# Two states a chunk in the expert stage: the product with C on GpSimd, the product with B into PSUM

## The chip, the core and the metric

The kernel runs on one core of a Trainium2 chip. The metric is the time of one execution on the device in microseconds (us). The core has five engines that run their own instruction streams and meet at semaphores: TensorE (PE, matmuls, writes PSUM), VectorE (DVE), ScalarE (ACT), GpSimd (POOL, reaches SBUF only) and SyncE (SP, which issues all the DMAs here).

## The reference, cut to what matters

Two layers over `x` [4, 512, 512]. Each layer has a selective scan ("cross attention" in name) and a feed-forward part. The first layer's feed-forward part is a mixture of two experts of eight; the second layer's scan does not depend on it, since it reads `ctx_1024` only and is gated by `z` at its end. Its core, per batch row `b`, channel `e` (512 of them) and state `n` (16 of them):

```
dA = exp(d[..., None] * A)                    # d: delta, [b, e] at a time step
state = state * dA + (d * u)[..., None] * B[:, None, :]
y = einsum('bdn,bn->bd', state, C) + D * u
```

and the experts', for the two selected experts `k`:

```
h = gelu(einsum('nd,kdf->knf', x, w1s) + b1s)      # f: 2048 hidden
y = einsum('knf,kfd->knd', h, w2s) + b2s           # out = sum over k of rw * y
```

## The kernel before, in words

The program has four stages, each ended by a barrier of all engines (`end_phase`): the attention stage (first layer's scan, with both layers' projections beside it), the **expert stage**, a short gate stage, and the second feed-forward part. The change is in the expert stage, where the second layer's scan runs beside the experts' matmuls.

The expert stage is a loop of 16 **units** `w = 0..15`. A unit does two independent things. (1) A quarter (512 hidden columns) of one expert for half of the tokens (1024): on TensorE eight up groups (512 tokens by 128 hidden each, 12 matmuls: float32 split into a high and a low float16 part, three products, four blocks of the contraction) and eight down groups (128 tokens by 512 columns, 12 matmuls). ScalarE applies the gelu to each up group and writes its high part; VectorE writes the low part (`lo_hidden`), and adds each down group to `x_sb` (`evac`). The weights' high parts are ScalarE's (`split_hi`), the low parts VectorE's (`lo_weights`); w1 and w2 take turns in one staging buffer. (2) One scan unit: one batch row, 128 channels on the partitions, 16 states of 512 time steps each. ScalarE makes `dA` by exponentials, VectorE the product with B (`b_times`), the scan (`scan`, one instruction over all states of a chunk, since `dA` is zero at each state's first step) and the product with C (`times_c`); TensorE adds up the states of a chunk by transposing them into one PSUM bank (`sum_chunk`), after a first product that puts `D * u` there; ScalarE copies the bank out (`copy_y`).

Before, a **chunk** is four states (2048 columns a partition), so a unit has four; two buffers `st` and `dA` take turns, and the product with B, the scan and the product with C all work in place in `st`. The order on each engine is written by hand: VectorE's body lists the four chunks' three instructions each between the low parts and the evacuations, and TensorE's loop calls `sum_chunk` at four places. The up groups take turns in PSUM banks 0 to 3, the down groups in 4 to 6, and bank 7 takes the sums. The second bias of an expert (`b2`) is added to its eight token tiles in one block of eight VectorE instructions ahead of the expert's four units. GpSimd has one instruction a unit, delta times u (line 1737); it has no other work in this stage. In the attention stage the same scan of the first layer already runs with two states a chunk, the product with B made by TensorE in PSUM and the product with C by GpSimd (line 1686).

## Time and profile before

| | |
|---|---|
| time, median of 3 runs | 2130.95 us (2126.66 to 2132.68) |
| the profiled execution's own time | 2130.89 us, span 2129.1 us |
| TensorE, matmuls | 1910.1 us busy (90% of the span) |
| VectorE | 1551.5 us (73%) |
| ScalarE | 1054.3 us (50%) |
| GpSimd | 504.0 us (24%) |
| attention stage, expert stage, the rest | 0 to 700, 700 to 1566, 1566 to 2129 us of the span |

The time is that of the whole execution; the span runs from its first to its last instruction. Busy shares are averages over stages with different limits, so a stage is read by itself. Matmuls are pipelined: the recorded length of a group of matmuls holds the pipeline's end, and the distance from its start to the start of the next one is what it costs TensorE.

### The profile page before, as it was taken

How to read it: one execution, taken by the hardware profiler on the slowest of the kernel's cores; microseconds unless marked ns; L12 is line 12 of the kernel's file. 1: busy time of each engine (PE TensorE's matmuls, PEld its weight loads, DVE VectorE, ACT ScalarE, POOL GpSimd, SP SyncE). 2: the span in 40 equal slices, each digit the busy share in tenths (PEclk: the TensorE clock that was granted, in tenths of full speed). 3: DMA queues.
4: the chain of work that ended last, by engine and by line, in shares of the span. 5: the costliest groups of instructions: out<-in, count | busy, mean ns of one | idle time of the engine just before them, and what ended most of it. 6: DMA issues, size and time to landing. Idle time of an engine off the chain costs nothing.

```text
span 2129.1 us, 26428 instructions
## 1 busy us (share of the span) xinstructions
PE 1910.1 (90%) x10514; PEld 1147.9 (54%) x10514; DVE 1551.5 (73%) x1321; ACT 1054.3 (50%) x1428; POOL 504.0 (24%) x222
## 2 busy tenths in 40 slices
PE   3998997998887699989998999999946999999999
PEld 1777776777686355545554555455523444444444
DVE  3777866866865799999999999999975545433333
ACT  3786686685774355545554555455523223312222
POOL 1689578468583000010000000100000000000000
PEclk8999998999997799999999999999967999999999
DMA  4113214214112811151125111511122111121111
GB/s 162 63 48 133 86 43 159 93 36 151 61 36 65 330 55 55 56 217 55 55 97 215 55 55 50 222 55 55 45 84 79 60 42 38 59 99 60 60 59 39
DMA packets 92574, 185.69 MB, mean 87 GB/s; under 512 B 10994, under 2 KB 27634, under 8 KB 88370
## 3 DMA queue, kind: packets, MB, share of 16 engines
q1 hardware_dynamic: 92466, 184.20, 24.8%
q8 instruction: 74, 1.21, 0.2%
q14 instruction: 34, 0.28, 0.0%
HBM read 152.32 MB, written 31.85 MB: 87 GB/s over the span
## 4 chain that ended last, share of the span: by engine, by line
PE 39%; DVE 39%; issue 7%; ACT 7%; POOL 5%; DMA 2%; SPq 1%; DVEq 0%; ACTq 0%; POOLq 0%
PE ps L755 25%; DVE st L1494 12%; DVE st L1509 6%; DVE st L1500 6%; PE ps L650 5%; DVE st L1343 3%; POOL st L1686 3%; DVE pool L1528 2%; PE ps L670 2%; DVE x_sb L1536 2%; DVE pool L1515 2%; PE ps L576 1%; ACT pool L1173 1%; POOL bc L1677 1%; ACT dA L1023 1%
## 5 line engine op out<-in xcount | busy, mean ns | idle before, releaser
L755 PE MATMUL ps<-pool 128*128 128x512 f16 x3840 | 849.5, 380 | 47.5 <-DVE x_sb L1536 21.9
L755 PEld LDWEIGHTS ps<-pool 128*128 128x128 f16 x3840 | 374.6, 98 | 495.0 <-DVE x_sb L1536 31.1
L1686 POOL TENSOR_TENSOR st<-st,bc 128x1024 f32<-128x1024 f32 x128 | 315.9, 2472 | 173.2 <-DVE st L1343 172.8
L1343 DVE TENSOR_TENSOR_SCAN st<-dA,ps 128x1024 f32<-128x1024 f32 x128 | 291.5, 2280 | 83.5 <-PE ps L670 72.8
L650 PEld LDWEIGHTS ps<-bc,x_sb 128*128 128x128 f32 x2048 | 260.2, 203 | 65.8 <-issue 48.0
L1494 DVE TENSOR_TENSOR_SCAN st<-dA,st 128x2048 f32<-128x2048 f32 x64 | 283.5, 4430 | 1.7
L650 PE MATMUL ps<-bc,x_sb 128*128 128x128 f32 x2048 | 271.8, 289 | 10.3 <-DVE st L1343 9.1
L1141 ACT ACTIVATE dA<-pt,negA 128x511 f32<-128x511 f32 x256 | 161.8, 709 | 194.0 <-DVE st L1494 182.1
L1737 POOL TENSOR_TENSOR pt<-pt 128x512 f32<-128x512 f32 x16 | 49.0, 3065 | 766.4 <-DMA pt<-prep 766.4
L1023 ACT ACTIVATE dA<-x_sb,negA 128x511 f32<-128x511 f32 x256 | 170.0, 713 | 82.6 <-DVE st L1343 82.2
L1162 ACT ACTIVATE pool<-ps,b1s 128x512 f32<-128x512 f32 x128 | 87.7, 686 | 190.1 <-DVE pool L1528 176.8
L1641 DVE SCALAR_TENSOR_TENSOR pool<-ps,bc 128x512 f32<-128x512 f32 x64 | 44.2, 691 | 186.4 <-ACT bc L1244 186.4
L755 PE MATMUL ps<-bc,pool 128*128 128x512 f16 x768 | 176.2, 379 | 1.8 <-DVEq L255 1.8
L755 PE MATMUL ps<-bc 128*128 128x512 f16 x768 | 176.2, 379 | 0.0
L1244 ACT ACTIVATE bc<-ps 128x512 f32<-128x512 f32 x64 | 38.2, 597 | 275.4 <-PE ps L755 275.3
L1500 DVE TENSOR_TENSOR st<-st,bc 128x2048 f32<-128x2048 f32 x64 | 146.7, 2292 | 0.0
L1509 DVE TENSOR_TENSOR st<-pt,bc 128x2048 f32<-128x2048 f32 x64 | 146.0, 2282 | 0.2
L775 PE MATMUL ps<-ident,st 128*128 128x128 f32 x1024 | 125.0, 276 | 17.4 <-DVE st L1500 17.3
L670 PE MATMUL ps<-ident,st 128*128 128x128 f32 x1024 | 134.5, 275 | 0.0
L775 PEld LDWEIGHTS ps<-ident,st 128*128 128x128 f32 x1024 | 115.4, 142 | 32.5 <-DVE st L1500 26.9
L755 PEld LDWEIGHTS ps<-bc 128*128 128x128 f16 x768 | 75.2, 98 | 90.6
L755 PEld LDWEIGHTS ps<-bc,pool 128*128 128x128 f16 x768 | 75.1, 98 | 89.9 <-issue 2.2
(143 smaller groups left out, 2006.8 us busy)
## 6 DMA issues: line engine op xcount, KB each, us to landing
pool<-in_w SPq DMA_DIRECT2D x33, 1024.0 KB, 5.4
bc<-bc SPq DMA_DIRECT2D x32, 1024.0 KB, 10.2
bc<-bc SPq DMA_DIRECT2D x32, 512.0 KB, 4.3
...
```

The source lines that it names most:

```text
L650: last = mm(bank[2 * (m % 2) + n][:, k * P:k * P + P], qT[:, u % ET, k, :], diagB[:, NS * c + n, k, :], start=True, stop=True)
L670: last = mm(bk[:, k * P:k * P + P], h0[:, m % NH, n, k * P:k * P + P], ident[:, :], is_transpose=True, start=False, stop=True, skip_group_ ...
L755: ins = mm(out, wt[a], tok[b], start=(first and m == 0), stop=(last_k and m == 2))
L775: last = mm(bank[7][:, t * P:t * P + P], st[:, c % 2, n, t * P:t * P + P], ident[:, :], is_transpose=True, start=False, stop=True, skip_gr ...
L1023: last = A(dA0[:, m % ND, n, 1:], delta0[:, et, 1:], ACT.Exp, scale=negA[0][:, et, NS * c + n:NS * c + n + 1])
L1141: last = A(dA[:, slot, n, 1:], delta, ACT.Exp, scale=negA[l][:, et, CH * c + n:CH * c + n + 1])
L1162: A(h32[:, f % 2], bank[f][:, :], ACT.Gelu_apprx_tanh, bias=b1s[:, k * FT + f:k * FT + f + 1], scale=1 / (S_X * S_W)).then_inc(h_full, 1)
L1343: V.tensor_tensor_scan(flat(h0[:, m % NH]), flat(dA0[:, m % ND]), ps[:, o:o + 2 * L], 0.0, ALU.mult, ALU.add).then_inc(scan_done, 1)
L1494: V.tensor_tensor_scan(flat(st[:, s]), flat(dA[:, s]), flat(st[:, s]), 0.0, ALU.mult, ALU.add).then_inc(dA_free[s], 1)
L1500: V.tensor_tensor(st[:, s], st[:, s], bc[:, 1, CH * c:CH * c + CH, :], ALU.mult).then_inc(p_ready[s], 1)
L1509: V.tensor_tensor(st[:, s], pt[:, et % 2, 2:3, :].to_broadcast([P, CH, L]), bc[:, 0, CH * c:CH * c + CH, :], ALU.mult).then_inc(bx_ready[s ...
L1686: G.tensor_tensor(h0[:, m % NH, :, :], h0[:, m % NH, :, :], cb0[:, NS * c:NS * c + NS, :], ALU.mult).then_inc(c_done, 1)
```

## The change

A chunk is now two states (1024 columns), so a unit has eight chunks, `c = 0..7`, counted through the stage by `m`; in the texts a *step* is what VectorE does for one of them. The product with B is written by VectorE into PSUM banks 6 and 7 (`bx1`), from where the scan reads it; the scan writes one of three buffers `h1`; the product with C is done on GpSimd in place there (`times_c1`), with delta times u (`q1`) between the fifth and the sixth product of the unit before. `dA1` has four buffers. TensorE's sums follow every second group, two chunks behind (`sums_after`). As banks 6 and 7 are taken, the up groups have banks 0 and 1, the down groups 2 to 4, and the sums bank 5; an up group waits for the gelu two groups back, no longer four. The addition of `b2` is spread over the units, two token tiles in each. The eight exponentials of a unit that ScalarE did ahead of the high part of w2 move behind the high part of w1 of the unit before, with the other eight.

```diff
-    dA = sb("dA", [P, 2, CH, L])
-    st = sb("st", [P, 2, CH, L])
+    sc = sb("sc", [P, 16 * L])
...
+    dA1 = v(sc, 0, ND1 * NS * L, "p (s n t) -> p s n t", s=ND1, n=NS)
+    b2b = v(sc, ND1 * NS * L, 2 * L, "p (s t) -> p s t", s=2)
+    h1 = v(sc, (ND1 + 1) * NS * L, NH1 * NS * L, "p (s n t) -> p s n t", s=NH1, n=NS)
...
+    BANK_DOWN, BANK_Y, BANK_BX = 2, 5, 6
+    bx1 = v(ps, 512 * BANK_BX, NS * L, "p (n t) -> p n t", n=NS)
...
         def sum_chunk(m):
...
+            u, c = m // NCH, m % NCH
+            bk = bank[BANK_Y]
             if c == 0:
                 if u:
...
-            pe.wait_ge(p_ready[c % 2], m // 2 + 1 + CR_TWO)
-            for n in range(CH):
+            pe.wait_ge(c1_done, m + 1)
+            for n in range(1 if c in PAIRED else NS):
                 for t in range(TT):
-                    last = mm(bank[7][:, t * P:t * P + P], st[:, c % 2, n, t * P:t * P + P], ident[:, :],
+                    last = mm(bk[:, t * P:t * P + P], h1[:, m % NH1, n, t * P:t * P + P], ident[:, :],
                               is_transpose=True, start=False, stop=True, skip_group_check=True)
-            last.then_inc(st_free[c % 2], 1)
+            last.then_inc(sum1_done, 1)
+
+        def sums_after(p):
+
+
+            if p % 2 and p // 2 - SUM_LAG + NCH * w >= 0:
+                sum_chunk(p // 2 - SUM_LAG + NCH * w)
...
-                            pe.wait_ge(h_full, 8 * w + 4 * g + f - 4 + 1 + CR_HID)
+                            n = FT * g + f
+                            pe.wait_ge(h_full, 8 * w + n - 2 + 1 + CR_HID)
                             for kd in range(KD):
-                                last = mm3(bank[f][:, :], [w1g[:, a, kd, f * P:f * P + P] for a in range(2)],
+                                last = mm3(bank[n % 2][:, :], [w1g[:, a, kd, f * P:f * P + P] for a in range(2)],
                                            [xT[:, a, kd, g * L:g * L + L] for a in range(2)], kd == 0, kd == KD - 1)
                             last.then_inc(up_done, 1)
...
+                            sums_after(n)
...
+                            sums_after(2 * FT + n)
+        for m in range(STEPS - SUM_LAG, STEPS):
+            sum_chunk(m)
...
+        def exps(m):
+            u, c = m // NCH, m % NCH
             if c == 0:
-                act.wait_ge(pt_in1[et % 2], 16 * (2 * b + et // 2) + 16)
-            act.wait_ge(dA_free[s], m + CR_ONE)
-            exp4(s, pt[:, et % 2, 1, 1:], 1, et, c).then_inc(dA_ready[s], 1)
+                act.wait_ge(pt_in1[u % 2], 16 * (u // 2) + 16)
+            if m >= ND1:
+                act.wait_ge(scan1_done, m - ND1 + 1)
+            for n in range(NS):
+                last = A(dA1[:, m % ND1, n, 1:], pt[:, u % 2, 1, 1:], ACT.Exp, scale=negA[1][:, u % ET, NS * c + n:NS * c + n + 1])
+            last.then_inc(dA1_done, 1)
...
-                exps(j, k, 0)
-                exps(j, k, 1)
                 split_hi(w2_in, 16 * w + 16, w2g[:, 0], stage, down_done, 8 * w + CR_DOWN, w2_hi)
...
-                exps(j, k, 2)
-                exps(j, k, 3)
+                for c in range(NCH * w + ND1, min(NCH * w + ND1 + NCH, STEPS)):
+                    exps(c)
...
+        def b_times(m):
+
+
+            u, c = m // NCH, m % NCH
             if c == 0:
-                dve.wait_ge(q1_ready, ET * b + et + 1)
-            if et == 0:
-                dve.wait_ge(bc_in[c], 32 * b + 32)
-            dve.wait_ge(st_free[s], m + CR_ST)
-            V.tensor_tensor(st[:, s], pt[:, et % 2, 2:3, :].to_broadcast([P, CH, L]), bc[:, 0, CH * c:CH * c + CH, :],
-                            ALU.mult).then_inc(bx_ready[s], 1)
+                dve.wait_ge(q1_ready, u + 1)
+            if u % ET == 0:
+                dve.wait_ge(bc_in[c // 2], 32 * (u // ET) + 32)
+            if m:
+                dve.wait_ge(scan1_done, m)
+            V.tensor_tensor(bx1, pt[:, u % 2, 2:3, :].to_broadcast([P, NS, L]), bc[:, 0, NS * c:NS * c + NS, :], ALU.mult).then_inc(bx1_done, 1)
+
+        def scan(m):
+            dve.wait_ge(dA1_done, m + 1)
+            dve.wait_ge(bx1_done, m + 1)
+            if m >= NH1:
+                dve.wait_ge(sum1_done, m - NH1 + 1)
+            V.tensor_tensor_scan(flat(h1[:, m % NH1]), flat(dA1[:, m % ND1]), flat(bx1), 0.0, ALU.mult, ALU.add).then_inc(scan1_done, 1)
...
+                def add_b2(w, t):
+
+
+                    dve.wait_ge(b2_in, 16 * j + 16)
+                    dve.wait_ge(evac_done, 8 * w + CR_EV)
+                    xt = x_sb[:, HTILES * (1 - hf) + t, :]
+                    V.scalar_tensor_tensor(out=xt, in0=b2b[:, i], scalar=cf(t, cbias), in1=xt, op0=ALU.mult, op1=ALU.add).then_inc(b2_used, 1)
 
...
+                    for c in range(NCH):
+                        m = NCH * w + c
+                        b_times(m)
+                        if c < FT:
+                            if c == 0:
+                                lo_weights(w2_hi, w + 1, w2g, w2_lo)
+                            for f in ((2 * c - 1, 2 * c) if c else (0,)):
+                                lo_hidden(w, f // FT, f % FT)
+                            if c in (1, 3):
+                                add_b2(w, 2 * k + c // 2)
+                        if c == FT:
+                            dve.wait_ge(b2_used, 2 * w + 2)
+                            lo_hidden(w, 1, FT - 1)
+                            lo_weights(w1_hi, w + 2, w1g, w1_lo)
+                        scan(m)
+                        if c >= FT:
+                            evac(w, 2 * (c - FT))
+                            if c < NCH - 1:
+                                evac(w, 2 * (c - FT) + 1)
+                    evac(w, 2 * FT - 1)
         end_phase(dve, 2)
...
-        for u in range(NB * ET):
+        def q1(u):
             gp.wait_ge(pt_in1[u % 2], 16 * (u // 2) + 16)
             G.tensor_tensor(pt[:, u % 2, 2, :], pt[:, u % 2, 1, :], pt[:, u % 2, 0, :], ALU.mult).then_inc(q1_ready, 1)
+
+        def times_c1(m):
+            u, c = m // NCH, m % NCH
+            if u % ET == 0:
+                gp.wait_ge(bc_in[c // 2], 32 * (u // ET) + 32)
+            gp.wait_ge(scan1_done, m + 1)
+            h = h1[:, m % NH1, :, :]
+            ins = G.tensor_tensor(h, h, bc[:, 1, NS * c:NS * c + NS, :], ALU.mult)
+            if c in PAIRED:
+                own.link(ins)
+                ins = G.tensor_tensor(h1[:, m % NH1, 0, :], h1[:, m % NH1, 0, :], h1[:, m % NH1, 1, :], ALU.add)
+            ins.then_inc(c1_done, 1)
+
+        q1(0)
+        for m in range(STEPS):
+            times_c1(m)
+            if m % NCH == 4 and m // NCH + 1 < NB * ET:
+                q1(m // NCH + 1)
```

On VectorE, at the start of the second unit, these rows stand there before (L1509 is the product with B, L1494 the scan, L1500 the product with C, L1528 a low part, L1515 the low part of the weights; what an instruction waits for is in brackets):

```order
L1509 TENSOR_TENSOR st<-pt,bc 128x2048 [waits st_free0,q1_ready]
L1494 SCALAR_TENSOR_TENSOR st<-dA,st 128x2048 [waits bx_ready0,dA_ready0]
L1528 SCALAR_TENSOR_TENSOR pool<-pool 128x512 [waits hid_hi]
L1500 TENSOR_TENSOR st<-st,bc 128x2048 [waits dA_free0]
L1528 SCALAR_TENSOR_TENSOR pool<-pool 128x512 [waits hid_hi]
L1515 SCALAR_TENSOR_TENSOR pool<-pool 128x2048 [waits w2_hi]
L1528 SCALAR_TENSOR_TENSOR pool<-pool 128x512 [waits hid_hi]
L1509 TENSOR_TENSOR st<-pt,bc 128x2048 [waits st_free1]
L1528 SCALAR_TENSOR_TENSOR pool<-pool 128x512 [waits hid_hi]
L1494 SCALAR_TENSOR_TENSOR st<-dA,st 128x2048 [waits bx_ready1,dA_ready1]
L1528 SCALAR_TENSOR_TENSOR pool<-pool 128x512 [waits hid_hi]
```

And in the changed program, from the same place on (L1506 is the product with B into PSUM, L1513 the scan, L1518 the weights, L1531 a low part, L1548 a row of the second bias):

```order
L1506 TENSOR_TENSOR ps<-pt,bc 128x1024 [waits scan1_done,q1_ready]
L1518 SCALAR_TENSOR_TENSOR pool<-pool 128x2048 [waits w2_hi]
L1531 SCALAR_TENSOR_TENSOR pool<-pool 128x512 [waits hid_hi]
L1513 SCALAR_TENSOR_TENSOR sc<-sc,ps 128x1024 [waits sum1_done,bx1_done,dA1_done]
L1506 TENSOR_TENSOR ps<-pt,bc 128x1024 [waits scan1_done]
L1531 SCALAR_TENSOR_TENSOR pool<-pool 128x512 [waits hid_hi] x2
L1548 SCALAR_TENSOR_TENSOR x_sb<-sc,cbias,x_sb 128x512 [waits evac_done,b2_in]
L1513 SCALAR_TENSOR_TENSOR sc<-sc,ps 128x1024 [waits sum1_done,bx1_done,dA1_done]
L1506 TENSOR_TENSOR ps<-pt,bc 128x1024 [waits scan1_done]
L1531 SCALAR_TENSOR_TENSOR pool<-pool 128x512 [waits hid_hi] x2
L1513 SCALAR_TENSOR_TENSOR sc<-sc,ps 128x1024 [waits sum1_done,bx1_done,dA1_done]
```

The products with C have gone, each product with B now waits for the scan in front of it, and the low parts stand between a product with B and its scan.

On VectorE in the second half of a unit, where the down groups are evacuated (L1536), before:

```order
L1515 SCALAR_TENSOR_TENSOR pool<-pool 128x2048 [waits w1_hi]
L1536 SCALAR_TENSOR_TENSOR x_sb<-ps,coef,x_sb 128x512 [waits evac_done,down_done]
L1509 TENSOR_TENSOR st<-pt,bc 128x2048 [waits st_free0]
L1536 SCALAR_TENSOR_TENSOR x_sb<-ps,coef,x_sb 128x512 [waits evac_done,down_done]
L1494 SCALAR_TENSOR_TENSOR st<-dA,st 128x2048 [waits bx_ready0,dA_ready0]
L1536 SCALAR_TENSOR_TENSOR x_sb<-ps,coef,x_sb 128x512 [waits evac_done,down_done]
L1500 TENSOR_TENSOR st<-st,bc 128x2048 [waits dA_free0]
L1536 SCALAR_TENSOR_TENSOR x_sb<-ps,coef,x_sb 128x512 [waits evac_done,down_done]
L1509 TENSOR_TENSOR st<-pt,bc 128x2048 [waits st_free1]
L1536 SCALAR_TENSOR_TENSOR x_sb<-ps,coef,x_sb 128x512 [waits evac_done,down_done]
L1494 SCALAR_TENSOR_TENSOR st<-dA,st 128x2048 [waits bx_ready1,dA_ready1]
L1536 SCALAR_TENSOR_TENSOR x_sb<-ps,coef,x_sb 128x512 [waits evac_done,down_done]
```

And in the changed program (L1539 is the evacuation):

```order
L1518 SCALAR_TENSOR_TENSOR pool<-pool 128x2048 [waits w1_hi]
L1513 SCALAR_TENSOR_TENSOR sc<-sc,ps 128x1024 [waits sum1_done,bx1_done,dA1_done]
L1539 SCALAR_TENSOR_TENSOR x_sb<-ps,coef,x_sb 128x512 [waits evac_done,down_done] x2
L1506 TENSOR_TENSOR ps<-pt,bc 128x1024 [waits scan1_done]
L1513 SCALAR_TENSOR_TENSOR sc<-sc,ps 128x1024 [waits sum1_done,bx1_done,dA1_done]
L1539 SCALAR_TENSOR_TENSOR x_sb<-ps,coef,x_sb 128x512 [waits evac_done,down_done] x2
L1506 TENSOR_TENSOR ps<-pt,bc 128x1024 [waits scan1_done]
L1513 SCALAR_TENSOR_TENSOR sc<-sc,ps 128x1024 [waits sum1_done,bx1_done,dA1_done]
L1539 SCALAR_TENSOR_TENSOR x_sb<-ps,coef,x_sb 128x512 [waits evac_done,down_done] x2
```

Two evacuations stand behind each scan, and the next product with B behind them.

On TensorE at the start of the second unit before (L755 are the matmuls of the up groups, L775 the sum of a chunk):

```order
L755 MATMUL ps<-pool 128x512 [waits h_full,w1_lo]
L755 MATMUL ps<-pool 128x512 x11
L755 MATMUL ps<-pool 128x512 [waits h_full]
L755 MATMUL ps<-pool 128x512 x11
L775 MATMUL ps<-ident,st 128x128 [waits p_ready1]
L775 MATMUL ps<-ident,st 128x128 x15
L755 MATMUL ps<-pool 128x512 [waits h_full]
L755 MATMUL ps<-pool 128x512 x11
L755 MATMUL ps<-pool 128x512 [waits h_full]
L755 MATMUL ps<-pool 128x512 x11
L755 MATMUL ps<-pool 128x512 [waits h_full]
L755 MATMUL ps<-pool 128x512 x11
```

And in the changed program (L761 the matmuls, L782 the sum):

```order
L761 MATMUL ps<-pool 128x512 [waits h_full,w1_lo]
L761 MATMUL ps<-pool 128x512 x11
L761 MATMUL ps<-pool 128x512 [waits h_full]
L761 MATMUL ps<-pool 128x512 x11
L782 MATMUL ps<-ident,sc 128x128 [waits c1_done]
L782 MATMUL ps<-ident,sc 128x128 x7
L761 MATMUL ps<-pool 128x512 [waits h_full]
L761 MATMUL ps<-pool 128x512 x11
L761 MATMUL ps<-pool 128x512 [waits h_full]
L761 MATMUL ps<-pool 128x512 x11
L782 MATMUL ps<-ident,sc 128x128 [waits c1_done]
L782 MATMUL ps<-ident,sc 128x128 x7
```

A sum of eight transposes follows every two groups, where one of sixteen stood behind two, and the next one only behind six more.

## Rows read from the trace of the kernel before

The columns of the timeline are: start in us, busy us, engine, line, operation, output<-input, shape, count, and in brackets the idle time before it and what ended it.

**Rows 1.** Windows view, expert stage: busy us (instructions) by engine, granted clock, DMA.
```profile
700.00:1566.00 866.00, 804.67 (x4224) 428.09 (x4224) 828.86 (x513) 436.89 (x593) 49.04 (x16) 0.98 0.28 101
```

**Rows 2.** Groups by line and form, whole span, as in the page's part 5.
```profile
L1686 POOL TENSOR_TENSOR st<-st,bc 128x1024 f32<-128x1024 f32 x128 | 315.9, 2472 | 173.2 <-DVE st L1343 172.8
...
L1343 DVE TENSOR_TENSOR_SCAN st<-dA,ps 128x1024 f32<-128x1024 f32 x128 | 291.5, 2280 | 83.5 <-PE ps L670 72.8 <-ACT dA L1023 8.3 <-PE ps L650 2.1
...
L1494 DVE TENSOR_TENSOR_SCAN st<-dA,st 128x2048 f32<-128x2048 f32 x64 | 283.5, 4430 | 1.7
...
L1500 DVE TENSOR_TENSOR st<-st,bc 128x2048 f32<-128x2048 f32 x64 | 146.7, 2292 | 0.0
...
L1509 DVE TENSOR_TENSOR st<-pt,bc 128x2048 f32<-128x2048 f32 x64 | 146.0, 2282 | 0.2
...
L1536 DVE SCALAR_TENSOR_TENSOR x_sb<-ps,coef,x_sb 128x512 f32<-128x512 f32 x128 | 94.5, 738 | 0.0
...
L1528 DVE SCALAR_TENSOR_TENSOR pool<-pool 128x512 f16<-128x512 f32 x128 | 93.5, 740 | 14.4 <-ACT pool L1167 14.4
...
L1515 DVE SCALAR_TENSOR_TENSOR pool<-pool 128x2048 f16<-128x2048 f32 x33 | 75.5, 2288 | 10.9 <-ACT pool L1173 10.9
...
L1545 DVE SCALAR_TENSOR_TENSOR x_sb<-pool,cbias,x_sb 128x512 f32<-128x512 f32 x32 | 22.6, 775 | 8.3 <-DMA pool<-in_b 8.0
```

**Rows 3.** Timeline, VectorE: first scan of the second and last unit.
```profile
773.41 4.42 DVE L1494 TENSOR_TENSOR_SCAN st<-dA,st 128x2048 f32<-128x2048 f32 x1
...
1513.92 4.42 DVE L1494 TENSOR_TENSOR_SCAN st<-dA,st 128x2048 f32<-128x2048 f32 x1
```

**Rows 4.** Timeline, TensorE in the seventh unit: start, busy us, line.
```profile
1036.68 13.11 PE L755 MATMUL ps<-pool 128*128 128x512 f16 x60
...
1049.63 1.05 PE L770 MATMUL ps<-yt,pt 128*128 128x128 f32 x8
...
1050.52 1.91 PE L775 MATMUL ps<-ident,st 128*128 128x128 f32 x16
```

**Rows 5.** Timeline, attention stage: GpSimd's product beside VectorE's scan.
```profile
258.61 2.37 POOL L1686 TENSOR_TENSOR st<-st,bc 128x1024 f32<-128x1024 f32 x1 [2.54 <-DVE st L1343]
...
259.09 2.28 DVE L1343 TENSOR_TENSOR_SCAN st<-dA,ps 128x1024 f32<-128x1024 f32 x1
```

**Rows 6.** Timeline, attention stage: a scan's end, both engines' next instruction.
```profile
577.08 2.29 DVE L1343 TENSOR_TENSOR_SCAN st<-dA,ps 128x1024 f32<-128x1024 f32 x1
...
579.29 1.20 DVE L1297 TENSOR_TENSOR pt<-x_sb,pool 128x1024 f32<-128x1024 f32 x1
...
579.45 3.25 POOL L1686 TENSOR_TENSOR st<-st,bc 128x1024 f32<-128x1024 f32 x1 [5.86 <-DVE st L1343]
```

**Rows 7.** Timeline, attention stage: VectorE behind a waiting GpSimd product.
```profile
504.65 3.32 POOL L1686 TENSOR_TENSOR st<-st,bc 128x1024 f32<-128x1024 f32 x1
...
505.80 3.25 DVE L1293 TENSOR_TENSOR x_sb<-x_sb,pt 128x1024 f32<-128x1024 f32 x1
```

**Rows 8.** Timeline, expert stage: ScalarE's hand-offs to TensorE and VectorE.
```profile
722.00 1.91 ACT L1173 ACTIVATE pool<-pool 128x2048 f16<-128x2048 f32 x1 [2.65 <-DMA pool<-in_w]
...
725.23 0.69 ACT L1162 ACTIVATE pool<-ps,b1s 128x512 f32<-128x512 f32 x1
...
725.97 7.94 PE L755 MATMUL ps<-pool 128*128 128x512 f16 x36 [0.29 <-ACT pool L1162]
...
726.67 0.69 DVE L1528 SCALAR_TENSOR_TENSOR pool<-pool 128x512 f16<-128x512 f32 x1 [0.38 <-ACT pool L1167]
...
1021.38 2.56 ACT L1141 ACTIVATE dA<-pt,negA 128x511 f32<-128x511 f32 x4 [3.95 <-DVE st L1494]
```

**Rows 9.** Timeline: TensorE's first matmuls, a sum after a wait, the last copy.
```profile
712.30 13.37 PE L755 MATMUL ps<-pool 128*128 128x512 f16 x48 [19.69 <-DMA pool<-xT]
...
1562.08 3.68 PE L775 MATMUL ps<-ident,st 128*128 128x128 f32 x16 [5.79 <-DVE st L1500]
...
1565.79 0.60 ACT L1180 ACTIVATE yt<-ps 128x512 f32<-128x512 f32 x1 [21.17 <-PE ps L775]
```

More of the change, by code:

```diff
@@ L24 @@
 ND, NH = 3, 4
+ND1, NH1 = 4, 3
 KC = DC // P
@@ L218, in build @@
     bc_in = [sem(f"bc_in{c}") for c in range(NC)]
-    dA_ready = two("dA_ready")
-    dA_free = two("dA_free")
-    bx_ready = two("bx_ready")
-    p_ready = two("p_ready")
-    st_free = two("st_free")
+    dA1_done, bx1_done, scan1_done, c1_done, sum1_done = (sem(n) for n in ("dA1_done", "bx1_done", "scan1_done", "c1_done", "sum1_done"))
+    dA1_zero = sem("dA1_zero")
     diag_ready = sem("diag_ready")
@@ L804, in _ @@
                             for f in range(FT):
-                                last = mm3(bank[4 + n % 3][:, :], [hT[:, a, g, f, t * P:t * P + P] for a in range(2)],
+                                last = mm3(bank[BANK_DOWN + n % 3][:, :], [hT[:, a, g, f, t * P:t * P + P] for a in range(2)],
                                            [w2g[:, a, f, :] for a in range(2)], f == 0, f == FT - 1)
                             last.then_inc(down_done, 1)
-                            if n == 1:
-                                sum_chunk(4 * w + 1)
-                            if n == 6:
-                                sum_chunk(4 * w + 2)
-        sum_chunk(NC * NB * ET - 1)
+                            sums_after(2 * FT + n)
+        for m in range(STEPS - SUM_LAG, STEPS):
+            sum_chunk(m)
         end_phase(pe, 2)
@@ L1136, in _ @@
         end_phase(act, 1)
-        def exp4(slot, delta, l, et, c):
-            for n in range(CH):
-                last = A(dA[:, slot, n, 1:], delta, ACT.Exp, scale=negA[l][:, et, CH * c + n:CH * c + n + 1])
-            return last
         def std(stats, done, n):
@@ L1175, in copy_y @@
         def copy_y(u):
-            act.wait_ge(st_free[1], 2 * u + 2 + CR_ST)
+            act.wait_ge(sum1_done, NCH * u + NCH)
             if u:
                 act.wait_ge(y1_out, 16 * u)
-            A(y1s, bank[7][:, :], ACT.Copy).then_inc(y_out_ready, 1)
+            A(y1s, bank[BANK_Y][:, :], ACT.Copy).then_inc(y_out_ready, 1)
         split_hi(w1_in, 16, w1g[:, 0], stage, up_done, CR_UP, w1_hi)
+        act.wait_ge(dA1_zero, 1)
+        for c in range(ND1):
+            exps(c)
         for j in range(NB):
@@ L1539, in _ @@
                 if j == 0:
                     dve.wait_ge(x_back, 32)
-                dve.wait_ge(b2_in, 16 * j + 16)
-                dve.wait_ge(evac_done, 32 * j + CR_EV)
-                for t in range(HTILES):
-                    xt = x_sb[:, HTILES * (1 - hf) + t, :]
-                    ins = V.scalar_tensor_tensor(out=xt, in0=b2b, scalar=cf(t, cbias), in1=xt, op0=ALU.mult, op1=ALU.add)
-                ins.then_inc(b2_used, 1)
-                dve.wait_ge(b2_used, j + 1 + CR_ONE)
                 for k in range(NG):
@@ L1549, in _ @@
                     w = 4 * j + k
-                    b_times(j, k, 0)
-                    scan(j, k, 0)
-                    lo_hidden(w, 0, 0)
-                    times_c(j, k, 0)
-                    lo_hidden(w, 0, 1)
-                    lo_weights(w2_hi, w + 1, w2g, w2_lo)
-                    lo_hidden(w, 0, 2)
-                    b_times(j, k, 1)
-                    lo_hidden(w, 0, 3)
-                    scan(j, k, 1)
-                    lo_hidden(w, 1, 0)
-                    times_c(j, k, 1)
@@ L1562, in _ @@
-                    lo_hidden(w, 1, 1)
-                    lo_hidden(w, 1, 2)
-                    lo_hidden(w, 1, 3)
-                    evac(w, 0)
-                    lo_weights(w1_hi, w + 2, w1g, w1_lo)
-                    evac(w, 1)
-                    b_times(j, k, 2)
-                    evac(w, 2)
-                    scan(j, k, 2)
-                    evac(w, 3)
-                    times_c(j, k, 2)
-                    evac(w, 4)
-                    b_times(j, k, 3)
-                    evac(w, 5)
```

62 lines of the change are left out of this document (21 added, 41 removed).

## The prediction

> **What bounds the kernel now.** I read the stages first, then the groups by line, then the order of time inside a unit. The expert stage (700 to 1566 us) is 866 us of the span; VectorE is busy 829 of them and TensorE 805 [rows 1]. The change touches only this stage. It has 16 units (16 pairs of a scan unit and a quarter of an expert), and the first scans of the second and the last unit stand 740.5 us and 14 units apart [rows 3]: **52.9 us a unit**, the four blocks of the second bias spread over it. VectorE has no gap there to speak of: the columns of idle time before its groups are near zero, and a unit holds four scans of 4.43, four products with C of 2.29, four with B of 2.28, eight low parts (lo_hidden) of 0.74, eight evacuations of 0.74 and two of the weights of 2.29 [rows 2]. So VectorE bounds it, but TensorE is close. Sixty matmuls start 12.95 us before the next group, so 0.216 each (the recorded length is 0.16 longer, the pipeline's end); the D product takes 0.89, sixteen transposes 1.91 - 0.16 = 1.75, so eight take 0.87 [rows 4]. A unit is 192 matmuls, one D product and 64 transposes, before and after: 41.4 + 0.9 + 7.0 = **49.3 us**. More than 3.6 us a unit can't be won while the granted clock stays at its upper level, 2.4 GHz, as it does through nearly all of this stage (0.98 on average) [rows 1].
>
> **The change on VectorE.** Products with C go (9.2 us a unit). Eight scans of 2.28 with the second operand in PSUM replace four of 4.43 (stage 1 has just this form) [rows 2]: 18.2 for 17.7. Eight products with B of half the size: one with two operands in SBUF and 1024 columns takes 1.20 [rows 6], so 9.6 for 9.1. That this one writes PSUM no row shows; below stands half of 2.28, 1.14, above 1.20 plus what a scan pays with an operand in PSUM (2.28 - 4.43/2 = 0.07), so 1.27. I take 1.20, its nearest row; four of them lie on the path below, so the ends are 0.3 us a unit either way. With low parts, evacuations, weights and 1.55 of bias rows, the work falls from 54 to 46 us a unit, below TensorE's. That isn't the new time, since GpSimd now has eight products with C of 2.37 a unit beside it, and the two share something.
>
> **What the port does.** GpSimd's product of this form takes 2.37 beside a scan, which keeps its 2.28 [rows 5]: a scan with one operand in PSUM doesn't disturb it. With two operands in SBUF it is otherwise: the VectorE product at 579.29 runs its 1.20 us; GpSimd's, at 579.45, 0.08 after the scan it waits for, takes 3.25, so it stood still until 580.49 and then took 2.21 [rows 6]. The other way round, a GpSimd product that ends at 507.97 makes VectorE's at 505.80 take 3.25: it ends 1.08 after GpSimd, and it lost the port by a wait of 0.04 on its own predecessor, GpSimd standing in line [rows 7]. The Trainium skill has it so ("SBUF — State Buffer", Who interferes with whom): the pair of ports is an exclusive lock, and who starts first holds it for the whole instruction; these rows agree.
>
> **A unit after, step by step.** Instructions that don't wait start 0.08 before the recorded end of the one in front (577.08 + 2.29 against 579.29) [rows 6], so a pitch is the length less 0.08: product with B 1.12, low part 0.61 (undisturbed it takes 0.69 [rows 8]), bias row 0.70, weights 2.21 [rows 2]. I count from the end of a unit's last scan.
> - *Start of the next unit.* ScalarE now has the last two exponentials after this scan, then the high part of w2, a table load and the first gelu. 0.09 + 1.32 for the exponentials, then 3.97 from the high part's start (722.00) to the matmul released by the gelu (725.97) [rows 8]: 5.38. Up-matmul group 2 waits for it, as there are two PSUM banks for these groups instead of four.
> - *TensorE to the end of group 6:* five groups of twelve matmuls, 12.95, the sums of two chunks 1.74 and D 0.89: 15.58. Here TensorE, not VectorE, sets the pace: VectorE needs 4.6 to 5.4 us a step and TensorE 6.05 (two groups and one sum).
> - *Group 6 to its low part:* 0.16 + 1.44 (gelu start to low part) [rows 8] = 1.60. It is then 22.56. VectorE gets there earlier: low part 0 follows the first gelu by 1.44 and ends at 6.8, scan 0 at 9.0, step 1 takes 5.35 (product with B, two low parts, a bias row, scan), step 2 4.65, and low part 5 ends at 20.8. GpSimd, in line since scan 2, takes the port in the gap and holds it to 23.0: 0.4 more.
> - *VectorE through steps 3 and 4:* low part 0.61, bias row 0.70, scan 2.28, product with B 0.03 + 1.12, low part 0.61, weights 2.21, scan 2.28: 9.84. At the scan's end the product with B starts 0.03 later and GpSimd 0.08 later, so VectorE has the port; GpSimd's product then falls under the next scan.
> - *Steps 5 to 7:* behind each scan stand two evacuations (one operand in PSUM), 1.3 us, in which GpSimd takes the port. So each step is 0.08 + 2.36 for GpSimd, 1.08 for the product with B, 0.03 + 2.28 for the scan: 5.83, three times 17.49. TensorE's 6.05 a step doesn't stop it over three steps.
>
> Sum: 5.38 + 15.58 + 1.60 + 0.4 + 9.84 + 17.49 = **50.3 us a unit**, 1.0 over TensorE's own 49.3.
>
> **What else moves, at no cost.** Sums lag two chunks behind their scan; the scan's new wait for the sum three chunks back is over some 5 us early on this walk, the sum's for GpSimd 3 us and more. Delta times u (one GpSimd instruction a unit, now between its fifth and sixth product) runs under a scan; without that cover it costs its half-size share of 2.37, 1.2 us a unit at most. The loads of pt and bc now wait for sums and GpSimd's products; they are needed some 25 us and more later, behind them in SP's queue stand the w1 loads and y1 stores, which have as long. Should one be late, GpSimd's queue stands at its delta times u, and then the product with B of the next unit.
>
> **The whole stage.** The first unit starts as before, at the w2 load: matmul at 725.97 [rows 8]. But TensorE then has done two groups instead of four, and idles some 5 us. A wait of 5.79 was enough to make sixteen transposes take 3.68 instead of 1.91, and the first 48 matmuls, after a long wait, took 13.37 instead of 10.37 [rows 9]: I add 3 us. Then 15 x 50.3 = 754.5, less 0.9 (a sum that the first unit lacks), 44.9 to the last scan, and 4.2 for GpSimd's last product, its sum and the copy of y: 725.97 + 3 + 754.5 - 0.9 + 44.9 + 4.2 = 1531.7. Before, this copy ended at 1566.39 [rows 9]. So **35 us less**. The profiled execution took 2130.89, as the median of the runs, 2130.95: **2096 us**.
>
> **The rivals.**
> 1. *GpSimd gets the port first after every scan.* The margin is 0.05 us, and the product with B now waits for its own scan, which stage 1's doesn't; a VectorE instruction with such a wait did lose the port, though to a GpSimd that stood in line already [rows 7]. Then every step is 5.83, plus 10.6 of low parts, bias rows and weights that lie between product and scan: 57.2 us a unit, 15 x 6.9 = 104 us more than my sum: 2200, slower than before. It decides from the point where GpSimd's instruction asks for the port ahead of VectorE's. Against it: VectorE's product held the port in the one race shown [rows 6]. The Trainium skill speaks for it ("Perfetto Trace Analysis", Optimizing Scalar/DVE Operations): as these two engines share a read port, moving work between them might not help.
> 2. *Only some of it.* GpSimd wins the race behind step 3 alone, which has no slack: 2.3 us a unit, 2130. Or the product with B costs 0.3 more in PSUM: four times a unit, 1.2, so 2114.
> 3. *TensorE bounds it outright.* If the gap at group 6 and the start of the unit are shorter than I count, a unit is 49.3: 15 us less, and without the cold start 3 more: 2078.
>
> **How the numbers follow.** My walk 0.58 (its own range 2083 to 2110), rival 3 0.10, rival 2 0.16, rival 1 0.13, something not seen 0.03. 2076 to 2132 leaves out rival 1 and the odd ends. A measurement here can't tell 0.3%, 6.4 us, from no change: faster 0.80 (the walk, rival 3, most of rival 2), same 0.06, slower 0.14.
>
> **What would show it.** The step from unit to unit near 50.3; GpSimd's products 2.4 us in steps 4 to 7 and over 3 in the steps before; VectorE's products with B near 1.2 in the first half and over 2 behind the evacuations; TensorE waiting under 1 us a unit, ahead of up-group 2 and of the down groups. Products with B of over 3 us in the first half, with GpSimd starting at once, are rival 1; a product with B of 1.5 undisturbed is rival 2's second half. Long waits of TensorE for sums would be a mistake of mine.

## The result: 2199 us, slower, and the profile after

The changed kernel takes **2199.34 us** (median of 4 runs, 2197.76 to 2201.3), beside 2130.53 for the kernel before: 1.0325 times the time, 95% interval 1.0308 to 1.0343. I had forecast 2096. The profiled execution took 2199.22, its span 2197.4.

The windows view of the expert stage (columns as in [rows 1]) and the groups by line (as in [rows 2]):

```profile
700.00:1634.00 934.00, 829.99 (x4224) 439.91 (x4224) 900.86 (x577) 439.35 (x592) 401.66 (x144) 0.94 0.26 93
```
```profile
L761 PE MATMUL ps<-pool 128*128 128x512 f16 x3072 | 723.7, 394 | 113.3 <-DVE x_sb L1539 86.8 <-DMA pool<-xT 19.7 <-ACT pool L1168 6.8
L1739 POOL TENSOR_TENSOR sc<-sc,bc 128x1024 f32<-128x1024 f32 x128 | 368.3, 2878 | 517.3 <-DVE sc L1513 517.3
...
L1506 DVE TENSOR_TENSOR ps<-pt,bc 128x1024 f32<-128x1024 f32 x128 | 226.9, 1772 | 18.3 <-DMA bc<-bc 14.9
L1531 DVE SCALAR_TENSOR_TENSOR pool<-pool 128x512 f16<-128x512 f32 x128 | 222.1, 1764 | 4.2 <-ACT pool L1173 3.7
```

The stage is 68 us longer (934 for 866 [rows 1]) and VectorE is busy 901 us of it: the work that left it has come back as standing. The low parts (L1531) take 1764 ns where they took 740 [rows 2], 128 x 1.02 = 131 us in all, with the same shape. GpSimd's products (L1739) take 2878, which is neither 2.37 nor 3.4 but a mixture. TensorE waits 86.8 us for evacuations (L1539), once in each of the 16 units.

VectorE and GpSimd in step 1 of a unit, and then in step 5 (timeline):

```profile
1067.27 2.28 DVE L1513 TENSOR_TENSOR_SCAN sc<-sc,ps 128x1024 f32<-128x1024 f32 x1
1069.59 1.23 DVE L1506 TENSOR_TENSOR ps<-pt,bc 128x1024 f32<-128x1024 f32 x1
1070.73 3.44 DVE L1531 SCALAR_TENSOR_TENSOR pool<-pool 128x512 f16<-128x512 f32 x2
...
1097.48 2.27 DVE L1513 TENSOR_TENSOR_SCAN sc<-sc,ps 128x1024 f32<-128x1024 f32 x1
1099.68 1.38 DVE L1539 SCALAR_TENSOR_TENSOR x_sb<-ps,coef,x_sb 128x512 f32<-128x512 f32 x2
1100.98 2.30 DVE L1506 TENSOR_TENSOR ps<-pt,bc 128x1024 f32<-128x1024 f32 x1
...
1069.63 3.39 POOL L1739 TENSOR_TENSOR sc<-sc,bc 128x1024 f32<-128x1024 f32 x1 [6.43 <-DVE sc L1513]
...
1099.84 2.36 POOL L1739 TENSOR_TENSOR sc<-sc,bc 128x1024 f32<-128x1024 f32 x1 [5.02 <-DVE sc L1513]
```

At the scan's end VectorE's product with B starts 0.04 ahead of GpSimd's product and runs its 1.23 us undisturbed, as in [rows 6]. GpSimd's ends at 1073.02; less its own 2.2 it began at 1070.82, where the product with B ends. So GpSimd goes next and not VectorE: two low parts take 3.44 where they take 1.28. In step 5 GpSimd runs beside two evacuations, and the product with B waits for it.

What TensorE sees (timeline, third down group):

```profile
1100.46 4.37 PE L761 MATMUL ps<-pool 128*128 128x512 f16 x12 [4.60 <-DVE x_sb L1539]
1104.66 1.04 PE L782 MATMUL ps<-ident,sc 128*128 128x128 f32 x8
```

Here it waits 4.60 us for the first evacuation (4.6 to 6.0 in the other units), and its next twelve matmuls take 4.37 where twelve take 2.75 (4.1 to 5.3 in the others). The granted clock is 0.50 in the first 2 us of that stretch (1100.4 to 1102.4), the 1.2 GHz level, 0.67 in the next 2, and 1.00 again from 1104.6 to 1108. From scan 0 to scan 4 of this unit pass 30.2 us (1067.27 to 1097.48), from there to the next scan 0 (1124.00) 26.5: 56.7 a unit (57.0 on average over 14 units), where 50.3 were forecast and 52.9 stood before.

### The profile page after: what moved, and what is told of

It is laid out like the page before. It is cut to its first block and busy times, and to the rows that moved or that the text cites. A ratio compares the mean times of both kernels' runs of the same rounds, so it can differ in the third digit from the quotient of the medians.

```text
span 2197.4 us, 26764 instructions
## 1 busy us (share of the span) xinstructions
PE 1932.6 (88%) x10514; PEld 1157.6 (53%) x10514; DVE 1623.4 (74%) x1385; ACT 1057.9 (48%) x1428; POOL 856.8 (39%) x350
## 5 line engine op out<-in xcount | busy, mean ns | idle before, releaser
L761 PE MATMUL ps<-pool 128*128 128x512 f16 x3840 | 890.8, 391 | 113.3 <-DVE x_sb L1539 86.8
L761 PEld LDWEIGHTS ps<-pool 128*128 128x128 f16 x3840 | 383.0, 100 | 567.5 <-DVE x_sb L1539 94.6
L1739 POOL TENSOR_TENSOR sc<-sc,bc 128x1024 f32<-128x1024 f32 x128 | 368.3, 2878 | 517.3 <-DVE sc L1513 517.3
L1679 POOL TENSOR_TENSOR sc<-sc,bc 128x1024 f32<-128x1024 f32 x128 | 316.1, 2474 | 170.9 <-DVE sc L1349 170.5
L1349 DVE TENSOR_TENSOR_SCAN sc<-sc,ps 128x1024 f32<-128x1024 f32 x128 | 291.5, 2281 | 80.3 <-PE ps L676 70.3
L1513 DVE TENSOR_TENSOR_SCAN sc<-sc,ps 128x1024 f32<-128x1024 f32 x128 | 291.8, 2279 | 4.6 <-issue 0.4
L1160 ACT ACTIVATE sc<-pt,negA 128x511 f32<-128x511 f32 x256 | 165.1, 710 | 255.1 <-DVE sc L1513 227.5
L1506 DVE TENSOR_TENSOR ps<-pt,bc 128x1024 f32<-128x1024 f32 x128 | 226.9, 1772 | 18.3 <-DMA bc<-bc 14.9
L1531 DVE SCALAR_TENSOR_TENSOR pool<-pool 128x512 f16<-128x512 f32 x128 | 222.1, 1764 | 4.2 <-ACT pool L1173 3.7
L1032 ACT ACTIVATE sc<-x_sb,negA 128x511 f32<-128x511 f32 x256 | 169.9, 713 | 81.3 <-DVE sc L1349 81.0
L761 PE MATMUL ps<-bc,pool 128*128 128x512 f16 x768 | 176.2, 379 | 1.8 <-DVEq L255 1.8
L761 PE MATMUL ps<-bc 128*128 128x512 f16 x768 | 176.2, 379 | 0.0
L676 PE MATMUL ps<-ident,sc 128*128 128x128 f32 x1024 | 134.2, 275 | 0.0
L782 PE MATMUL ps<-ident,sc 128*128 128x128 f32 x1024 | 133.3, 274 | 0.1
L782 PEld LDWEIGHTS ps<-ident,sc 128*128 128x128 f32 x1024 | 120.4, 142 | 23.5 <-issue 3.0
L761 PEld LDWEIGHTS ps<-bc 128*128 128x128 f16 x768 | 75.1, 98 | 90.6
L761 PEld LDWEIGHTS ps<-bc,pool 128*128 128x128 f16 x768 | 75.0, 98 | 89.9 <-issue 2.2
```

Of the source, the lines that this page charges most:

```text
L676: last = mm(bk[:, k * P:k * P + P], h0[:, m % NH, n, k * P:k * P + P], ident[:, :], is_transpose=True, start=False, stop=True, skip_group_ ...
L761: ins = mm(out, wt[a], tok[b], start=(first and m == 0), stop=(last_k and m == 2))
L782: last = mm(bk[:, t * P:t * P + P], h1[:, m % NH1, n, t * P:t * P + P], ident[:, :], is_transpose=True, start=False, stop=True, skip_group ...
L1032: last = A(dA0[:, m % ND, n, 1:], delta0[:, et, 1:], ACT.Exp, scale=negA[0][:, et, NS * c + n:NS * c + n + 1])
L1160: last = A(dA1[:, m % ND1, n, 1:], pt[:, u % 2, 1, 1:], ACT.Exp, scale=negA[1][:, u % ET, NS * c + n:NS * c + n + 1])
L1349: V.tensor_tensor_scan(flat(h0[:, m % NH]), flat(dA0[:, m % ND]), ps[:, o:o + 2 * L], 0.0, ALU.mult, ALU.add).then_inc(scan_done, 1)
```

## Experiments

Theory 1, from which I started: a waiting GpSimd gets the port behind a VectorE instruction that writes PSUM, as the product with B now does, so order can mend it. I took it from a place of the kernel before at which GpSimd stood through several VectorE instructions that write SBUF (at the end of this document). Theory 2: it gets it at the end of any. Theory 3: not the port but TensorE's closer coupling makes the unit longer. The unit is the mean distance from the first scan of a unit to that of the next, over the 14 units of [rows 3]; the ratio is to the kernel before, run beside it.

| run | us | ratio, 95% interval | unit, us |
|---|---|---|---|
| the change | 2199.3 | 1.0325 (1.0308 to 1.0343) | 57.0 |
| e1 low parts first | 2204.3 | 1.0332 (1.0314 to 1.0349) | 57.0 |
| e2 product with B early | 2209.8 | 1.0356 (1.0339 to 1.0374) | 57.5 |
| e3 C on one column | 2077.0 | one run | 49.3 |
| e6 C on VectorE | 2143.3 | 1.0057 (1.0042 to 1.0073) | 53.4 |
| e7 under the scan, steps 0 to 3 | 2098.2 | 0.9834 (0.9818 to 0.9850) | 50.3 |
| e4 under the scan, steps 0 to 6 | 2080.7 | 0.9758 (0.9745 to 0.9771) | 49.5 |
| e5 as e4, w1's low part later | 2078.7 | 0.9749 (0.9736 to 0.9763) | 49.3 |

**m1, the port by itself.** A kernel of its own with ten cells like this one:

```
scan (one operand in PSUM)      -> releases GpSimd's product and X
X, then low parts with no gap   (VectorE)
product 128x1024                (GpSimd)
```

> This kernel holds none of the reference's computation: it measures the port alone. In each cell a scan with one operand in PSUM releases at once a GpSimd product of 128x1024 (two SBUF operands, about 2.2 us of its own) and a row of VectorE instructions with no gap between them: a first one X, which has the port 0.05 us ahead, and then others that read two SBUF operands (low parts of 128x512, 0.69 each). Cells by X: A product into PSUM, B the same product into SBUF, C a low part into SBUF, D product into PSUM and a product behind it, E two products into SBUF, F a low part into PSUM, G two low parts into SBUF, then the product into PSUM, then a low part of 1024, H a scan from SBUF, I two products into PSUM, J an instruction with one operand in PSUM.
> Theory 1 (a waiting GpSimd gets the port at the end of a VectorE instruction that writes PSUM, and of a scan, but not between instructions that write SBUF): GpSimd's product takes 1.1 + 2.2 = 3.3 in A, D, F and I, 4.4 in H, 2.4 in J; but in B it waits for the product and four low parts (3.5 + 2.2 = 5.7), in C for four low parts (2.4 + 2.2 = 4.6), in E for two products and a low part (1.1 + 1.1 + 1.1 + 2.2 = 5.5), in G for two low parts and the product (2.3 + 2.2 = 4.5).
> Theory 2 (a waiting GpSimd gets the port at the end of any VectorE instruction): 3.3 in A, B, D, E, F and I, 2.8 in C and G, 4.4 in H, 2.4 in J, and VectorE's second instruction is 2.2 longer in every cell but J's.

Cells A, C and J, VectorE and GpSimd (timeline; each cell's four repetitions lie within 0.1 us):

```profile
19.57 1.23 DVE L73 TENSOR_TENSOR ps<-a,fx 128x1024 f32<-128x1024 f32 x1
19.71 3.28 POOL L49 TENSOR_TENSOR gA<-gA,e 128x1024 f32<-128x1024 f32 x1 [8.26 <-DVE hs L93]
20.71 4.63 DVE L69 SCALAR_TENSOR_TENSOR l<-a,fx 128x512 f16<-128x512 f32 x4
...
35.83 4.64 DVE L69 SCALAR_TENSOR_TENSOR l<-a,fx 128x512 f16<-128x512 f32 x4
35.87 2.84 POOL L49 TENSOR_TENSOR gC<-gC,e 128x1024 f32<-128x1024 f32 x1 [4.76 <-DVE hs L93]
...
92.14 1.23 DVE L77 SCALAR_TENSOR_TENSOR sx<-ps,fx 128x1024 f32<-128x1024 f32 x1
92.19 2.34 POOL L49 TENSOR_TENSOR gJ<-gJ,e 128x1024 f32<-128x1024 f32 x1 [4.62 <-DVE hs L93]
```

GpSimd's product takes 3.3 to 3.4 in A, B, D, E, F and I, 2.8 in C and G, 4.4 in H, 2.3 in J: theory 2 in every cell. Where X writes is the same to it (B as A), and behind one low part it goes ahead of the second (C). **Theory 1 falls.**

**e1, low parts first**, in steps 1, 2 and 4:

```diff
-b_times(m); low parts; bias row; scan(m)
+low parts; bias row; b_times(m); scan(m)
```

> Only the order changes: in steps 1, 2 and 4 of a unit the low parts, the bias row and the low part of w1 stand ahead of the product with B, which then has the scan (one operand in PSUM) right behind it.
> Theory 1 (the port goes to a waiting GpSimd behind an instruction that writes PSUM, not between two that write SBUF): in these steps GpSimd waits through the low parts and the product and then runs under the scan; VectorE's low parts are back at 0.69. Three of the four losses of 2.2 us go, the one of step 3 stays and lies in a wait for TensorE anyway: 50.3 to 52 us a unit, 15 units by 5 us less: 2096 to 2125.
> Theory 2 (at the end of any VectorE instruction): the loss only moves to the second low part; 56.7 us a unit, 2199, no change.
> Theory 3 (not the port but TensorE's closer coupling, two banks for up groups and the sums two chunks behind, makes the unit 56.7): no change, 2199.

2204.3, and 57.0 us a unit as in the change: theory 1 falls in the kernel too. Step 2 (timeline of VectorE, then GpSimd):

```profile
1080.00 3.43 DVE L1531 SCALAR_TENSOR_TENSOR pool<-pool 128x512 f16<-128x512 f32 x2
1083.35 1.22 DVE L1506 TENSOR_TENSOR ps<-pt,bc 128x1024 f32<-128x1024 f32 x1
...
1080.16 2.71 POOL L1742 TENSOR_TENSOR sc<-sc,bc 128x1024 f32<-128x1024 f32 x1 [5.17 <-DVE sc L1513]
```

The two low parts take 3.43 again, GpSimd now going in between them.

**e2, product with B early**, in the second half:

```diff
-scan(m); evac; evac; b_times(m + 1)
+scan(m); b_times(m + 1); evac; evac
```

> Only the order changes: in the second half of a unit (steps 5 to 7) the product with B stands directly behind the scan before it, ahead of the two evacuations. GpSimd then waits 1.1 us for it and runs under the evacuations and the next scan, which have an operand in PSUM.
> All theories of the port: a step of VectorE falls from 5.9 (2.36 GpSimd, 1.1 product, 2.3 scan) to 1.1 + 1.3 + 2.3 = 4.7, three times 1.2 = 3.6 us a unit less, as long as TensorE's evacuations don't wait longer; TensorE needs 6.05 for two groups and a sum, so the step can't go under that over the long run. Theory 1 or 2 (VectorE's chain bounds the unit): 53 us a unit, 15 x 3.6 = 54 us less, 2145; if TensorE's pace holds the second half, nothing comes of it, 2199. Theory 3 (TensorE's coupling bounds): 2199.

2209.8: no faster, if anything slower (1.0356 for 1.0325). VectorE's step did fall to 4.8 (1099.92 to 1104.69), and then it waits for TensorE, as the timeline of TensorE and of one evacuation show:

```profile
1104.18 5.30 PE L761 MATMUL ps<-pool 128*128 128x512 f16 x12 [5.41 <-DVE x_sb L1539]
...
1109.52 0.75 DVE L1539 SCALAR_TENSOR_TENSOR x_sb<-ps,coef,x_sb 128x512 f32<-128x512 f32 x1 [0.62 <-PE ps L761]
```

The first evacuation, for which TensorE stands, comes 1.1 us later behind the product with B, and from there on the half is TensorE's: 27.5 us for 26.5 in the unit shown, 27.3 for 26.7 on average. So VectorE sets the first half of a unit; in the second, TensorE has no gap either from the first evacuation on, and a faster VectorE wins nothing there. Of my two figures, 2145 and no change, the second is the nearer.

**e3, the product with C on one column** of 512:

```diff
-G.tensor_tensor(h, h, bc[...], ALU.mult)
+G.tensor_tensor(h[:, :, 0:1], h[:, :, 0:1], bc[..., 0:1], ALU.mult)
```

> GpSimd's product with C covers only the first of the 512 time steps of each state, so GpSimd holds the port for next to nothing; every instruction, wait and order else is that of the changed kernel.
> Theories 1 and 2 (the port): low parts back at 0.69, products with B 1.2 everywhere, and the unit is that of TensorE, 49.3 to 50.3 us: 2080 to 2096.
> Theory 3 (TensorE's coupling): the waits stay without GpSimd's product, over 54 us a unit, above 2150.

2077.0, in one run; it leaves out the product with C for the other 511 time steps. With order and waits untouched, the low parts are at 688 ns on average, and TensorE stands for no evacuation: the whole 122 us between this and the change hang on GpSimd's product, and theory 3 falls. (e4 and e5, which compute all of it, come to the same time.)

**e4, the product with C starts with the next scan:**

```diff
 gp.wait_ge(scan1_done, m + 1)
+if c in (0, 2): gp.wait_ge(b2_used, 2 * u + 1 + c // 2)
+if c == 1: gp.wait_ge(hid_lo, 8 * u + 5 + CR_TWO)
+if c == 3: gp.wait_ge(w1_lo, u + 2 + CR_ONE)
+if FT <= c < NCH - 1: gp.wait_ge(bx1_done, m + 2)
```

> Only what GpSimd's product with C waits for is changed: it no longer starts at the end of its own scan but with the next one, that is when VectorE has finished the instruction that stands ahead of the next scan (the bias row or low part in steps 1 to 3, the low part of w1 in step 4, the product with B in steps 5 to 7; the last product of a unit starts behind its scan as before). VectorE's order is that of the changed kernel.
> Theory 2 (a waiting GpSimd gets the port at the end of any VectorE instruction, so its product costs VectorE 2.2 us wherever the next one reads two SBUF operands; beside the scan it costs nothing): low parts 0.69, products with B 1.2, GpSimd's products 2.4; the unit is TensorE's 49.3 and a wait for the first evacuation of at most 1: 49.3 to 50.3 us, 2080 to 2096.
> Theory 4 (the port's loss goes, but each sum now comes 3 us and more later behind its scan, TensorE waits for it, and the scan three steps on waits for the sum): 52 us a unit or more, 2120 or above.

2080.7. VectorE and GpSimd in step 2, and TensorE (timeline):

```profile
1079.63 1.36 DVE L1506 TENSOR_TENSOR ps<-pt,bc 128x1024 f32<-128x1024 f32 x1
1080.90 0.68 DVE L1531 SCALAR_TENSOR_TENSOR pool<-pool 128x512 f16<-128x512 f32 x1
...
1082.77 2.28 DVE L1513 TENSOR_TENSOR_SCAN sc<-sc,ps 128x1024 f32<-128x1024 f32 x1
...
1083.00 2.36 POOL L1747 TENSOR_TENSOR sc<-sc,bc 128x1024 f32<-128x1024 f32 x1 [3.10 <-DVE pool L1531]
...
1077.93 5.34 PE L761 MATMUL ps<-pool 128*128 128x512 f16 x24
1083.11 1.05 PE L777 MATMUL ps<-yt,pt 128*128 128x128 f32 x8
1084.00 1.04 PE L782 MATMUL ps<-ident,sc 128*128 128x128 f32 x8
1084.87 5.34 PE L761 MATMUL ps<-pool 128*128 128x512 f16 x24
```

GpSimd's 2.36 us lie beside the scan's 2.28, the low part behind product B is at 0.68, and TensorE runs from group to group without a wait: it is the bound. Only waits of GpSimd were added, and the time falls by 119 us. The sums do not come too late (theory 4 falls).

**e5, w1's low part moved as well:**

```diff
 (e4, and in GpSimd's waits)
-if c == 3: gp.wait_ge(w1_lo, u + 2 + CR_ONE)
+if c == 3: gp.wait_ge(hid_lo, 8 * u + 8 + CR_TWO)
 (VectorE, step 4)
-lo_weights(w1_hi, w + 2, w1g, w1_lo)
 (step 6, ahead of b_times)
+lo_weights(w1_hi, w + 2, w1g, w1_lo)
```

> As the run beside it, and the low part of w1 moved on VectorE from ahead of the scan of step 4 to behind the evacuations of step 5, where VectorE has time left; GpSimd's product of step 3 then waits for the last low part of the hidden block.
> Theory 2: the first evacuation comes 2.2 us earlier, TensorE doesn't wait for it, and the unit is TensorE's own 49.3 us with nothing added: 2075 to 2082.
> Theory 4: the sums stay late, no better than the run beside it.

2078.7, not to be told from e4; the 7.3 us that TensorE waited for evacuations in e4 are gone, and there was no more to win. Both beat the kernel before by 2.4 to 2.5%.

**e6, the product with C on VectorE**, in the new form:

```diff
 (VectorE)
 scan(m)
+dve.wait_ge(scan1_done, m + 1)
+V.tensor_tensor(h, h, bc[:, 1, ...], ALU.mult).then_inc(c1_done, 1)
 (GpSimd)
-times_c1(m)
+gp.wait_ge(scan1_done, m + 1)
```

> The product with C goes back to VectorE, directly behind its scan, in the new form (two states a chunk, product with B into PSUM); GpSimd has only delta times u left. All else is the changed kernel.
> Theory 2: in steps 1 to 4 GpSimd's 2.2 us of the port are replaced by 1.1 us of VectorE, so VectorE, which now does 9 us more work a unit, is faster all the same: 56.7 - 4 x 1.1 = 52.3 us a unit if TensorE's half holds, 46 + 9 = 55 if VectorE has no gap: 2131 to 2172, below the changed kernel's 2199.
> If not the port but VectorE's amount of work sets the unit, it is 56.7 + 9: above 2300.

2143.3. All of the change but GpSimd's part (two states a chunk, the product with B in PSUM, two banks for the up groups, the new places of the sums and of `b2`) costs 0.6% together; moving the product with C from there to GpSimd costs 56 us more, started at its scan's end, and wins 63 started with the next scan.

**e7, only steps 0 to 3 wait for the next scan:**

```diff
 (e4)
-if FT <= c < NCH - 1: gp.wait_ge(bx1_done, m + 2)
```

> As e4, but only the products with C of steps 0 to 3 of a unit start with the next scan; those of steps 4 to 7 start behind their own scan as in the changed kernel, so VectorE's products with B of steps 5 to 7 stand 1.1 us behind GpSimd again.
> If the loss lies in the first half alone (steps 5 to 7 take VectorE 5.9, and TensorE needs 6.05 there): as e4, 2078 to 2085.
> If each product that VectorE waits for costs, wherever it stands: three times 1.1 us a unit more, 50 us more, 2130.

2098.2, between the two. Steps 5 to 7 stand 5.91 apart, and TensorE then waits for the start of the next unit:

```profile
1059.75 2.29 DVE L1513 TENSOR_TENSOR_SCAN sc<-sc,ps 128x1024 f32<-128x1024 f32 x1
...
1065.65 2.29 DVE L1513 TENSOR_TENSOR_SCAN sc<-sc,ps 128x1024 f32<-128x1024 f32 x1
...
1071.56 2.29 DVE L1513 TENSOR_TENSOR_SCAN sc<-sc,ps 128x1024 f32<-128x1024 f32 x1
...
1079.07 5.35 PE L761 MATMUL ps<-pool 128*128 128x512 f16 x24 [0.60 <-ACT pool L1168]
```

Most of the 1.1 us a step is hidden under TensorE's 6.05, the rest comes out at the start of the unit. This kernel is the walk of the prediction: GpSimd beside the scan in the first half, behind its own scan in the second.

**m2, late requests:**

```diff
 gp.wait_ge(trig, n)
+for i in range(k): gp.sem_inc(late, 1)    (k = 0 to 20)
+gp.wait_ge(late, total)
```

> No part of the reference's computation: the port alone again. Behind a scan VectorE runs, with no gap, in S a product into SBUF and four low parts, in T four low parts and a product, in U an instruction with one operand in PSUM and four low parts. GpSimd's product comes 0 to some 1.5 us after the scan's end (0, 2, 4, 6, 9, 12, 16 and 20 semaphore increments of its own ahead of it), so that its request falls early or late into VectorE's instructions.
> Theory 2 as it stands: whenever it asks, it gets the port at the end of the VectorE instruction that runs, 2.2 us after that instruction's end at the latest, and one VectorE instruction is 2.2 us longer.
> Theory 2b (from the kernel before, where GpSimd asked in the middle of a low part and stood through three more instructions): only a request that comes early in a VectorE instruction wins its end; a late one waits until VectorE has a gap or an instruction with an operand in PSUM, so GpSimd's product takes up to 5 us there and VectorE's low parts stay at 0.69.

One cell of S with 16 increments:

```profile
254.95 4.63 DVE L75 SCALAR_TENSOR_TENSOR l<-a,fx 128x512 f16<-128x512 f32 x4
255.13 2.71 POOL L55 TENSOR_TENSOR gS<-gS,e 128x1024 f32<-128x1024 f32 x1 [6.03 <-POOLq L51]
```

Asked 0.2 us into a low part, GpSimd starts 0.5 later, at its end. In all cells of S the four low parts take 4.63, in those of T 4.64, one length of GpSimd's product more than alone: theory 2, whenever it asks. 2b falls.

**m3, released by a load:**

```diff
 gp.wait_ge(trig, n)
+gp.wait_ge(came, 16 * loads)    (K and L)
```

> No part of the reference's computation: the port alone. VectorE runs a row of twelve instructions that read two SBUF operands and write SBUF, with no gap (low part of 512, product of 2048 in place, two low parts, three times). GpSimd's product is released by a load that a third engine issues in K (512 columns) and L (1024), and by VectorE's scan in M (512) and N (1024).
> Theory 2: whatever released it, it gets the port at the end of the VectorE instruction in which it asks: K 1.13 and L 2.2 and at most 2.3 of standing; M 0.6 + 1.13 = 1.7, N 0.6 + 2.2 = 2.8.
> Theory 2c (from the kernel before, where a product of delta times u, released by a load, stood through three VectorE instructions five times): one that a load released stands until VectorE has a gap: K and L take 5 us and more, M and N as by theory 2.

K 1.3 to 1.4, L 2.5 to 2.6, M 1.8, N 2.8: theory 2 again. 2c falls for the place at which the load landed, 0.2 to 0.4 us before the end of a product of 2048 in all eight cells.

## Why the prediction was wrong

- **The step that failed**: "so VectorE has the port; GpSimd's product then falls under the next scan". The first half of the sentence held (1069.59 ahead of 1069.63, product with B 1.23). The second did not: between the product and the scan stand low parts that read two SBUF operands, and GpSimd, in line, is served at the product's end. Four boundaries a unit (steps 1 to 4) by 3.44 - 1.29 = 2.15 are 8.6 us, less the 2.2 that VectorE in my walk stood for group 6 anyway: 6.4, and 50.3 + 6.4 = 56.7, as measured in the unit shown. I had [rows 6] for one instruction and took it for the whole row behind it. The Trainium skill ("SBUF — State Buffer", Who interferes with whom) says that who starts first has the pair for the whole instruction: for that instruction the trace agrees (1.23), and m1 shows that it ends there.
- **The trace of the kernel before had shown it.** In [rows 7] GpSimd's product ends at 507.97, so less its 2.2 it began near 505.8, and there the VectorE instruction ahead of the one that stood ends (504.34 + 1.42). I put the lost port down to a wait of 0.04; m1 has no such wait and the same order. And behind the product of [rows 6] a VectorE instruction of 128x4, which takes 0.17 with GpSimd idle (at 673.77), takes 2.12 and ends with GpSimd's product:

```profile
504.34 1.42 DVE L1292 SCALAR_TENSOR_TENSOR pt<-pt 128x1024 f32<-128x1024 f32 x1
...
580.61 2.12 DVE L1316 TENSOR_SCALAR rstd<-rstd 128x4 f32<-128x4 f32 x1
```

- **The other parts of the walk held, TensorE's wait apart (below).** From scan 4 to the next scan 0 I had 26.5 us, measured 26.5 in the change and 26.7 in e7 (1103.92 to 1130.63); from scan 0 to scan 4 I had 23.8, measured 30.2 in the change and 23.5 in e7 (1080.38 to 1103.92). So e7, in which GpSimd does what my walk had it do, has 50.3 a unit and 2098 us, for 50.3 and 2096. The product with B into PSUM took 1.23 for 1.20, the scan 2.28.
- **Rival 1** had the time, 2200, by another way: it put GpSimd first behind every scan and ahead of the product with B, and that does not happen in the first half. Its point of decision, GpSimd asking ahead of VectorE, was not reached. Its sum comes out because the loss is the same 2.2 us a step there, one instruction later. The rule beside it (the Trainium skill, "Perfetto Trace Analysis", Optimizing Scalar/DVE Operations: between these two engines offloading might not help) is borne out by e6 against the change, 2143 and 2199, and limited by e4, 2081.
- **Rival 3's** floor, 49.3 and 2078, is where e3, e4 and e5 stand.
- "TensorE waiting under 1 us a unit" missed for the same reason: 4.6 in the unit shown, and 1.6 for the lower clock behind it. The signs that I named for GpSimd and the product with B came (3.4 and 2.4 us, 1.23 and 2.3); none of them looked at the low parts, where the loss was.
